# Graph attention with layer norm: sums of two tiles in the two column halves of TensorE

## The chip, the cores and the metric

One Trainium2 chip, all 8 cores, each running the same program on its own 512 of the 4096 rows. The metric is device time in microseconds of the slowest core. Within a core the engines are TensorE (PE; its weight loads are listed apart as PEld), VectorE (DVE), ScalarE (ACT), GpSimd (POOL) and SyncE (SP), each with a queue that it works off in order; they wait for one another on semaphores.

## The reference

```python
scores = (Wh @ a1)[:, None] + (We @ a2)[None, :]      # Wh = x @ W, We = entity_embs @ W
e = jnp.where(scores > 0, scores, ALPHA * scores)     # ALPHA = 0.2
e = jnp.where(adj > 0, e, NEG_BIG)                    # adj is 4096 x 4096
attention = softmax(e, axis=1)
h_prime = attention @ entity_embs + item_embs         # item_embs = x, 64 features
x = layernorm(x + elu(h_prime), axis=-1)
```

The softmax of a row runs over 4096 entities. Numerator and denominator are both sums over the entities: of prob times the 64 features, and of prob itself (the row sum).

## The kernel before

A core holds its 512 rows along the free axis and takes the 4096 entities in 32 tiles of 128 partitions. The tiles form four groups of 4, 4, 8 and 16 (`GROUPS`; the last starts at tile `LATE` = 16). The adjacency comes in seven loads issued by GpSimd, the fifth with 8 tiles, the others with 4.

A group is set up first. VectorE turns each load into a `wall` (L336), 0 or a huge number. TensorE counts on it (`count_levels`, L669), ScalarE makes `reached` from the counts (L531), TensorE makes `lev` and `top` from it (`level_row`, L681 to L687), ScalarE copies `lev` to `low_row` (L538), and VectorE makes `m_row` (`make_max`, L348), an upper bound of the scores of each row. `max_columns` (L703, L705) turns the change of that bound to columns, and ScalarE makes the factors `rescale` of it (L542), by which older sums are brought to the new bound.

Then each tile t goes through three steps. `m_wall` = m_row + wall: VectorE for the even tiles (L356; tiles 0 and 1, 16 and 17 as a pair in one instruction), GpSimd for the other odd ones (L303), and two DMAs issued by GpSimd that add into the wall for tiles 22, 24, 26 and 28, 30 (`add_by_dma`, L289). `z` (VectorE, L369) in a ring of 6 buffers. `prob` = exp(z + bias) (ScalarE, L574), 128x512 in float32, all 32 kept.

TensorE sums a tile with the 65 columns of `ent` (64 features and a column of ones) as weights and the 512 columns of prob moving (`sums`, L714), into one of two banks `numer` in turn by group, so that a group starts in the other bank while the last one is copied. In the last group the 512 columns are summed in two halves of 256 (`half_sums`, L726) into two banks; the second half of the last six tiles is put behind the first half of all of them, and the first half is turned in between. After a group ScalarE copies the 65x512 sums to SBUF (`copy_sums`, L548), TensorE transposes them in four chunks (`turn_sums`, L750), and VectorE adds them to `acc` (`take_sums`, L386), of which ScalarE has made a scaled copy (`scale_sums`, L558).

The order of every queue is written out by hand: at loop index t an engine does its own step of tile t (TensorE that of tile t - 1), and the constants ending in `_SLOT` say at which index the rest stands, copies at 6, 14, 20 (`COPY_SLOT`), turns at 8, 15, 22 (`TURN_SLOT`), counts of the last three loads at 8, 9, 10.

The end runs in two halves of 256 rows: copy (L596), turn (L738), `add_rows` (L408 to L415), exp (L601), `norm_rows` (L422 to L435), `scale_rows` (L442), and a DMA to the output.

Of the kernel before, what the change touches and what calls it, by code (L numbers as in the profile page):

```python
# [12 lines left out]
P = 128  # L13
# [23 lines left out]
COPY_SLOT = (6, 14, 20)  # L37
TURN_SLOT = (8, 15, 22)
# [8 lines left out]
HALF_TILES = 6  # L47
BY_DMA = ((22, 24, 26), (28, 30))
# [3 lines left out]
def gat_layernorm(nc, adj_t, x_t, x_rows, ent_rows, w_a, out):  # L52
# [24 lines left out]
    BY_DVE = [0] + list(range(2, TILES, 2))  # L77
    LATE = START[G - 1]
    PAIRED = (0, LATE)
    BY_POOL = [t for t in range(3, TILES, 2) if t - 1 not in PAIRED]  # L80
    DMA_OF = {t: k for k, tiles in enumerate(BY_DMA) for t in tiles}
    BY_DVE = [t for t in BY_DVE if t not in DMA_OF]
    assert all(t >= LATE + 4 for t in DMA_OF)
    HALF = LEVELS // 2
# [5 lines left out]
    with ExitStack() as ctx:  # L90
# [27 lines left out]
        numer_sb = sb("numer_sb", [FE, N_I], F32)  # L118

        ent = sb("ent", [P, TILES, FE], F32)  # L120
# [8 lines left out]
        ident = sb("ident", [P, P], F32)  # L129
        ident_bf = sb("ident_bf", [P, P], BF16)  # L130
# [49 lines left out]
        consts_made = sem("consts_made")  # L180
        x_less_made = sem("x_less_made")
# [39 lines left out]
        m_wall_by_pool = sem("m_wall_by_pool")  # L221
        m_wall_by_dma = [sem(f"m_wall_by_dma{k}") for k in range(len(BY_DMA))]
        z_made = sem("z_made")
        prob_made = sem("prob_made")
        sums_made = sem("sums_made")
# [20 lines left out]
        y_out_made = sem("y_out_made")  # L246

# [20 lines left out]
        def _(pool):  # L268
# [23 lines left out]
            for t in BY_POOL:  # L292
                if t == LATE + 3:
                    pool.wait_ge(m_wall_by_dve, BY_DVE.index(LATE) + 1)
                    add_by_dma(0)
                if t == LATE + 7:
                    add_by_dma(1)
                if t - 1 in DMA_OF:
                    pool.wait_ge(z_made, t - YR + 1)
                else:  # L300
                    pool.wait_ge(m_wall_by_dve, BY_DVE.index(t - 1) + 1)
                pool.wait_ge(walls_made, LOAD_OF[t] + 1)
                nc.gpsimd.tensor_tensor(m_wall[:, t % YR, :], m_row[:, GROUP_OF[t] % 2, :], tile_of(wall, t),  # L303
                                        ALU.add).then_inc(m_wall_by_pool, 1)

        @block.vector
        def _(dve):
# [43 lines left out]
            def add_walls(t):  # L351
                g = GROUP_OF[t]
                n = 2 if t in PAIRED else 1
# [6 lines left out]
            def make_z(t):  # L360
                if t >= ZR:
                    dve.wait_ge(prob_made, t - ZR + 1)
                if t in BY_POOL:
                    dve.wait_ge(m_wall_by_pool, BY_POOL.index(t) + 1)
                elif t in DMA_OF:
# [38 lines left out]
            def add_rows(n, bank):  # L404
# [3 lines left out]
                nc.vector.tensor_tensor(acc[:, part, :], bank[:, 0:CC * FE].rearrange("p (c f) -> p c f", f=FE),  # L408
# [105 lines left out]
            add_rows(1, lev)  # L514
# [5 lines left out]
        def _(act):  # L520
# [71 lines left out]
            def copy_last(n, bank):  # L592
                part = slice(n * CUT, (n + 1) * CUT)
                act.wait_ge(sums_made, G + n)
                act.wait_ge(sums_turned, G - 1)
                nc.scalar.copy(numer_sb[:, part], bank[0:FE, part]).then_inc(sums_copied, 1)  # L596
# [14 lines left out]
            copy_last(0, numer[(G - 1) % 2])  # L611
            exp_rows(0)
            copy_last(1, absent)
# [5 lines left out]
        def _(pe):  # L619
# [88 lines left out]

            def sums(t):
                g = GROUP_OF[t]  # L710
                if t == START[g] and g >= 2:
                    pe.wait_ge(sums_copied, g - 1)
                pe.wait_ge(prob_made, t + 1)
# [112 lines left out]
```

## Time and profile before

| what | value |
|---|---|
| median of 3 runs | 70.72 us (70.65 to 71.09) |
| the profiled execution | 70.44 us |
| span of its slowest core | 68.4 us (the 8 cores: 66.7 to 68.4) |
| busy in the span: TensorE, VectorE, ScalarE, GpSimd | 56.0, 50.8, 41.1, 23.3 us |

The span runs from the first to the last instruction of the core; 2.0 us of the profiled execution lie outside it. A float32 matmul shows as two records, each with its weight load. Records of TensorE overlap at their ends, since matmuls are pipelined, so the pace is read from start to start. The same holds to a lesser degree for the other engines.

### The profile page before, as it was taken

The numbers are of one execution on the slowest core, as the hardware profiler recorded it, in microseconds if no ns is written. First come the engines' busy times: TensorE is split into PE (matmuls) and PEld (weight loads), VectorE is DVE, ScalarE is ACT, GpSimd is POOL, SyncE is SP. The second block draws the span as 40 slices with busy tenths as digits, with TensorE's granted clock in tenths as the row PEclk, the third lists the DMA queues.
The fourth block names the chain that finished last, engine by engine and source line by source line (L and its number), as shares of the span: only waits on it lengthen the run. The fifth ranks groups of instructions, "written<-read, shape, count | busy, mean of one in ns | idle before, by whom it ended". The sixth has DMA issues, their size and how long they took to land.

```text
span 68.4 us, 932 instructions; the slowest of 8 cores (66.7 to 68.4 us)
## 1 busy us (share of the span) xinstructions
PE 56.0 (82%) x252; PEld 26.8 (39%) x254; DVE 50.8 (74%) x128; ACT 41.1 (60%) x104; POOL 23.3 (34%) x30
## 2 busy tenths in 40 slices
PE   2969999897989719899599999999999999991000
PEld 1247732232573113322246333355666663641000
DVE  3019796895959099979999948979775999268850
ACT  3400860974474608999986599529996799214220
POOL 5009930000006006606336600868999800000000
PEclk9999999999999999999999999999999999999955
DMA  0898899999999999899900000087180000000011
GB/s 0 184 253 178 155 101 163 139 163 151 175 180 177 192 153 192 141 187 180 189 7 0 0 0 0 0 126 104 23 131 10 0 0 0 0 0 0 0 43 38
DMA packets 2853, 6.38 MB, mean 93 GB/s; under 512 B 352, under 2 KB 1504, under 8 KB 2720
## 3 DMA queue, kind: packets, MB, share of 16 engines
q0 software_dynamic: 1680, 4.85, 45.4%
q1 hardware_dynamic: 1024, 1.21, 7.4%
q10 hardware_dynamic: 144, 0.27, 1.4%
q8 instruction: 2, 0.03, 0.2%
q14 instruction: 3, 0.02, 0.1%
HBM read 9.73 MB, written 0.13 MB: 144 GB/s over the span
## 4 chain that ended last, share of the span: by engine, by line
PE 40%; DMA 30%; DVE 9%; ACT 9%; issue 5%; POOL 3%; DVEq 0%; ACTq 0%
DMA adj<-adj_t 25%; PE numer L714 12%; PE numer L726 11%; PE absent L726 8%; PE absent L669 5%; DMA wa<-w_a 5%; ACT prob L574 4%; ACT thermo L525 3%; POOL adj L279 3%; PE turned L750 1%; DVE stats L430 1%; PE aux L633 1%; DVE z L369 1%; DVE m_row L348 1%; DVE h L415 1%
## 5 line engine op out<-in xcount | busy, mean ns | idle before, releaser
L303 POOL TENSOR_TENSOR m_wall<-m_row,wall 128x512 bf16<-128x512 bf16 x14 | 16.8, 1338 | 23.0 <-DVE m_wall L356 23.0
L574 ACT ACTIVATE prob<-z,s_bias 128x512 f32<-128x512 f32 x32 | 22.0, 717 | 4.3 <-DVE z L369 4.3
L369 DVE SCALAR_TENSOR_TENSOR z<-s1p,s_kink,m_wall 128x512 f32<-128x512 f32 x27 | 19.4, 747 | 1.1 <-POOL m_wall L303 0.9
L714 PE MATMUL numer<-prob,ent 128*65 128x512 f32 x32 | 15.6, 601 | 0.0
L726 PE MATMUL numer<-prob,ent 128*65 128x256 f32 x32 | 9.2, 383 | 0.0
L669 PE MATMUL absent<-wall,thermo 128*128 128x512 bf16 x31 | 7.9, 380 | 1.6 <-DVE wall L336 0.8
L726 PE MATMUL absent<-prob,ent 128*65 128x256 f32 x32 | 8.8, 379 | 0.0
L525 ACT ACTIVATE thermo<-steps_row,s_next 128x128 bf16<-128x128 bf16 x20 | 6.9, 391 | 2.3 <-DVE s_next L465 2.3
L336 DVE TENSOR_SCALAR wall<-adj 128x2048 bf16<-128x2048 bf16 (+1 forms) x7 | 5.4, 769 | 3.3 <-DMA adj<-adj_t 3.3
L622 PE MATMUL numer<-ones_bf 128*128 128x512 bf16 x14 | 5.9, 546 | 1.2 <-DVE eps L312 1.2
L714 PEld LDWEIGHTS numer<-prob,ent 128*65 128x65 f32 x32 | 3.9, 137 | 5.6 <-ACT prob L574 2.3
L627 PE MATMUL turned<-ent,ones 128*128 128x256 f32 x16 | 5.7, 507 | 0.0
L726 PEld LDWEIGHTS numer<-prob,ent 128*65 128x65 f32 x32 | 4.1, 137 | 3.5 <-ACT prob L574 1.2
L323 DVE TENSOR_TENSOR ent_wa<-ent,aux 128x640 f32<-128x640 f32 (+2 forms) x4 | 2.7, 680 | 3.6 <-PE aux L633 3.2
L356 DVE TENSOR_TENSOR m_wall<-m_row,wall 128x512 bf16<-128x512 bf16 (+1 forms) x11 | 5.2, 470 | 0.1
L726 PEld LDWEIGHTS absent<-prob,ent 128*65 128x65 f32 x32 | 4.3, 138 | 2.3
L563 ACT ACTIVATE ent_wa<-ent_wa 128x64 f32<-128x64 f32 x10 | 2.4, 243 | 4.7 <-DVE ent_wa L323 4.7
L279 POOL DMA_DIRECT2D adj<-adj_t x7 | 3.9, 584 | 3.6 <-PE aux L633 3.5
L669 PEld LDWEIGHTS absent<-wall,thermo 128*128 128x128 bf16 x32 | 2.7, 97 | 5.7 <-DVE wall L336 3.0
L627 PEld LDWEIGHTS turned<-ent,ones 128*128 128x128 f32 x16 | 4.2, 262 | 1.0
L531 ACT ACTIVATE reached<-absent,reach_col 128x512 bf16<-128x512 f32 x4 | 2.7, 682 | 2.5 <-PE absent L669 2.5
L348 DVE SCALAR_TENSOR_TENSOR m_row<-low_row,low_width,top 128x512 bf16<-128x512 f32 x4 | 3.0, 744 | 1.5 <-ACT low_row L538 1.0
(92 smaller groups left out, 57.8 us busy)
## 6 DMA issues: line engine op xcount, KB each, us to landing
adj<-adj_t POOLq DMA_DIRECT2D x6, 512.0 KB, 15.1
adj<-adj_t POOLq DMA_DIRECT2D x1, 1024.0 KB, 21.8
ent<-ent_rows SPq DMA_DIRECT2D x2, 325.0 KB, 4.9
wall<-m_row POOLq DMA_DIRECT2D x1, 384.0 KB, 4.7
ent<-ent_rows ACTq DMA_DIRECT2D x1, 260.0 KB, 3.2
wall<-m_row POOLq DMA_DIRECT2D x1, 256.0 KB, 3.8
ent<-ent_rows SPq DMA_DIRECT2D x1, 130.0 KB, 5.6
xt<-x_t SPq DMA_DIRECT2D x1, 128.0 KB, 5.5
```

The costliest lines, as they stand in the source:

```text
L279: pool.dma_start(tile_of(adj, LOAD_AT[v], LOADS[v]), tile_of(adj_t, LOAD_AT[v], LOADS[v])).then_inc(adj_loaded[v], 16)
L303: nc.gpsimd.tensor_tensor(m_wall[:, t % YR, :], m_row[:, GROUP_OF[t] % 2, :], tile_of(wall, t), ALU.add).then_inc(m_wall_by_pool, 1)
L336: nc.vector.tensor_scalar(tile_of(wall, LOAD_AT[v], LOADS[v]), tile_of(adj, LOAD_AT[v], LOADS[v]), 0.0, WALL, ALU.is_le, ALU.mult).then_in ...
L356: nc.vector.tensor_tensor(m_wall[:, t % YR:t % YR + n, :], m_row[:, g % 2, :].unsqueeze(1).to_broadcast([P, n, N_I]), tile_of(wall, t, n). ...
L369: nc.vector.scalar_tensor_tensor(out=z[:, t % ZR, :], in0=s1p[:, :], scalar=s2_kink[:, t:t + 1], in1=tile_of(wall, t) if t in DMA_OF else ...
L525: nc.scalar.activation(thermo[:, t, :], steps_row[:, :], ACT.Relu, bias=s2_next[:, t:t + 1], scale=-1.0).then_inc(thermo_by_act, 1)
L574: nc.scalar.activation(prob[:, t, :], z[:, t % ZR, :], ACT.Exp, bias=s2_bias[:, t:t + 1]).then_inc(prob_made, 1)
L622: nc.tensor.matmul(numer[1][:, :], ones_bf[:, :], ones_bf[:, :].unsqueeze(1).to_broadcast([P, N_I // P, P]), start=True, stop=True)
L627: nc.tensor.matmul(turned[:, 0:PER * F], ones[:, :], ent[:, n * PER:(n + 1) * PER, 0:F], start=n == 0, stop=n == NE - 1, skip_group_check= ...
L669: mm = nc.tensor.matmul(absent[:, :], thermo[:, n, :], tile_of(wall, n), start=n == 0, stop=n == START[g + 1] - 1, skip_group_check=True)
L714: mm = nc.tensor.matmul(numer[g % 2][0:FE, :], ent[:, t, :], prob[:, t, :], start=t == START[g], stop=t == START[g + 1] - 1)
L726: mm = nc.tensor.matmul(bank[0:FE, part], ent[:, t, :], prob[:, t, part], start=t == LATE, stop=t == TILES - 1)
```

## The change

The sums take two column halves of TensorE. The weights are now 64 columns, and a tile writes either partitions 0 to 63 or partitions 64 to 127 of a bank: an even tile's features go to the lower half, an odd tile's to the upper one. Each group uses two banks, one for each half of the 512 columns; in a bank columns 0 to 255 hold features, columns 256 to 511 row sums. The row sums come from matmuls with 64 columns of ones. For ten pairs of tiles (`SUMMED`) GpSimd adds the two tiles of prob first, in float32, and one such matmul for each half of the rows serves the pair (`weigh_pair`); for the other twelve tiles they run on prob itself (`sum_alone`).

Groups 0 to 2 all use the same two banks, and group 3 uses `absent` and `lev`. Copies are of 128x512, two for each group. The transposes become `fold_chunk`: per chunk of 128 rows one matmul against `fold` (two identities above each other, which adds the halves) and one of one column against 1/64. The walls of tiles 0 to 23 are made in pairs on VectorE, tiles 24 to 31 by two DMAs. The last six tiles are no longer split into two passes.

```diff
-COPY_SLOT = (6, 14, 20)
-TURN_SLOT = (8, 15, 22)
+COPY_SLOT = (5, 9, 18)
+TURN_SLOT = (6, 13, 20)
-HALF_TILES = 6
-BY_DMA = ((22, 24, 26), (28, 30))
+SUMMED = (4, 5, 6, 8, 9, 10, 11, 12, 13, 14)
+PAIR_SLOTS = 4
+BY_DMA = ((24, 25, 26, 27), (28, 29, 30, 31))
...
+        def banks_of(g):
+            return (absent, lev) if g == G - 1 else (numer[0], numer[1])
...
+            for k, q in enumerate(SUMMED):
+                if 2 * q == LATE:
                     pool.wait_ge(m_wall_by_dve, BY_DVE.index(LATE) + 1)
-                    add_by_dma(0)
...
+                    for n in range(len(BY_DMA)):
+                        add_by_dma(n)
+                if k >= PAIR_SLOTS:
+                    pool.wait_ge(pair_used, k - PAIR_SLOTS + 1)
+                pool.wait_ge(prob_made, 2 * q + 2)
+                nc.gpsimd.tensor_tensor(pair_sum(k), prob[:, 2 * q, :], prob[:, 2 * q + 1, :], ALU.add).then_inc(pair_made, 1)
...
             def copy_sums(g):
-                act.wait_ge(sums_made, g + 1)
                 if g >= 1:
                     act.wait_ge(sums_turned, g)
-                nc.scalar.copy(numer_sb[:, :], numer[g % 2][0:FE, :]).then_inc(sums_copied, 1)
+                for n in range(2):
+                    act.wait_ge(sums_made, 2 * g + n + 1)
+                    nc.scalar.copy(numer_sb[:, n, :], banks_of(g)[n][:, :]).then_inc(sums_copied, 1)
...
+            def add_up(at, n, half, col, weights, moving):
+                g = GROUP_OF[at]
+                out = banks_of(g)[n][half * F:(half + 1) * F, col * CUT:(col + 1) * CUT]
+                first = (g, n, half) not in begun
+                begun.add((g, n, half))
+                return nc.tensor.matmul(out, weights, moving[:, n * CUT:(n + 1) * CUT], start=first, stop=False, skip_group_check=True)
+
+            def numerator(t, n, half):
+                return add_up(t, n, half, 0, ent[:, t, :], prob[:, t, :])
+
+            def open_group(g):
+                if g == G - 1:
+                    pe.wait_ge(reached_made, G)
+                    pe.wait_ge(rescale_made, G - 1)
+                elif g >= 1:
+                    pe.wait_ge(sums_copied, 2 * g)
+
+            def sum_pair(t):
+                pe.wait_ge(prob_made, t + 2)
+                for n in range(2):
+                    numerator(t, n, 0)
+                    numerator(t + 1, n, 1)
+
+            def weigh_pair(q):
+                pe.wait_ge(pair_made, SUMMED.index(q) + 1)
+                k = SUMMED.index(q)
+                add_up(2 * q, q % 2, 0, 1, ones[:, 0:F], pair_sum(k))
+                add_up(2 * q, 1 - q % 2, 1, 1, ones[:, 0:F], pair_sum(k)).then_inc(pair_used, 1)
+
+            def sum_alone(t):
+                pe.wait_ge(prob_made, t + 1)
+                for n in range(2):
+                    if t % 2 == 0:
+                        numerator(t, n, 0)
+                        add_up(t, n, 1, 1, ones[:, 0:F], prob[:, t, :])
+                    else:
+                        add_up(t, n, 0, 1, ones[:, 0:F], prob[:, t, :])
+                        mm = numerator(t, n, 1)
+                        if t + 1 in START:
+                            mm.then_inc(sums_made, 1)
+
             def sums(t):
                 g = GROUP_OF[t]
...
+                q = t // 2
+                if t == START[g]:
+                    open_group(g)
+                if q in SUMMED:
+                    if t % 2 == 1:
+                        sum_pair(t - 1)
+                        if t > START[g] + 1 and q - 1 in SUMMED:
+                            weigh_pair(q - 1)
+                else:
+                    sum_alone(t)
+                    if t % 2 == 0 and t > START[g] and q - 1 in SUMMED:
+                        weigh_pair(q - 1)
+
+            def fold_chunk(bank, c):
+                n = c // CC
+                at = c % CC * P
+                nc.tensor.matmul(bank[:, c * FE:c * FE + F], numer_sb[:, n, at:at + P], fold[:, :], start=True, stop=True)
+                return nc.tensor.matmul(bank[:, c * FE + F:(c + 1) * FE], numer_sb[:, n, CUT + at:CUT + at + P], share[:, :],
+                                        start=True, stop=True)
...
-            for t in range(TILES - HALF_TILES, TILES):
-                half_sums(t, 0)
-            for t in range(TILES - HALF_TILES, TILES):
-                half_sums(t, 1)
-                if t == TILES - 4:
-                    turn_last(0, turned)
-            turn_last(1, lev)
+            turn_last(0, turned)
+            turn_last(1, top)
```

## Rows read from the trace of the kernel before

**Rows 1.** The page: busy tenths in 40 slices of the span, and TensorE's granted clock.
```profile
PE   2969999897989719899599999999999999991000
PEclk9999999999999999999999999999999999999955
```

**Rows 2.** The chain that ended last, its end: start us, us, engine, tile, line.
```profile
55.71 1.76 PE numer L726 x8
...
60.24 0.30 DVE acc L408
```

**Rows 3.** The timeline of all engines, the end: start us, us, instruction [idle before, releaser].
```profile
58.82 0.37 ACT L596 COPY numer_sb<-numer 65x256 f32<-65x256 f32 x1 [0.74 <-PE numer L726]
...
61.28 0.31 ACT L601 ACTIVATE eh<-h 128x128 f32<-128x128 f32 x1 [2.09 <-DVE h L415]
...
66.09 0.29 DVE L442 TENSOR_TENSOR y_out<-centered,rstd 128x128 f32<-128x128 f32 x1 [0.40 <-ACT rstd L609]
```

**Rows 4.** The timeline of TensorE: starts and durations, x the records merged.
```profile
28.43 2.99 PE L714 MATMUL numer<-prob,ent 128*65 128x512 f32 x6
...
33.18 1.90 PE L669 MATMUL absent<-wall,thermo 128*128 128x512 bf16 x8 [0.48 <-DVE wall L336]
...
40.81 4.49 PE L714 MATMUL numer<-prob,ent 128*65 128x512 f32 x10
...
45.48 0.17 PE L703 MATMUL lev<-ones_bf,m_row 1*128 1x1 bf16 x1
```

**Rows 5.** The timeline of ScalarE.
```profile
29.59 0.71 ACT L574 ACTIVATE prob<-z,s_bias 128x512 f32<-128x512 f32 x1
...
37.04 0.91 ACT L558 ACTIVATE scaled<-turned,rescale 128x65 f32<-128x65 f32 x4
...
39.30 0.69 ACT L531 ACTIVATE reached<-absent,reach_col 128x512 bf16<-128x512 f32 x1 [0.75 <-PE absent L669]
...
45.86 0.17 ACT L542 ACTIVATE rescale<-lev 128x4 f32<-128x4 f32 x1 [1.30 <-PE lev L705]
...
49.81 2.56 ACT L574 ACTIVATE prob<-z,s_bias 128x512 f32<-128x512 f32 x4
...
53.41 4.67 ACT L574 ACTIVATE prob<-z,s_bias 128x512 f32<-128x512 f32 x7 [1.04 <-DVE z L369]
```

**Rows 6.** Groups by line and form: count, busy us, mean ns of one, idle before.
```profile
L369 DVE SCALAR_TENSOR_TENSOR z<-s1p,s_kink,m_wall 128x512 f32<-128x512 f32 x27 | 19.3, 743 | 1.1 <-POOL m_wall L303 0.9
...
L356 DVE TENSOR_TENSOR m_wall<-m_row,wall 128x512 bf16<-128x512 bf16 x9 | 3.8, 417 | 0.1
...
L538 ACT COPY low_row<-lev 128x512 f32<-128x512 f32 x4 | 2.3, 573 | 0.6 <-PE lev L681 0.6
...
L356 DVE TENSOR_TENSOR m_wall<-m_row,wall 128x1024 bf16<-128x1024 bf16 x2 | 1.4, 692 | 0.1
```

**Rows 7.** The timeline of VectorE.
```profile
36.95 0.68 DVE L336 TENSOR_SCALAR wall<-adj 128x2048 bf16<-128x2048 bf16 x1
...
41.17 0.75 DVE L348 SCALAR_TENSOR_TENSOR m_row<-low_row,low_width,top 128x512 bf16<-128x512 f32 x1 [1.04 <-ACT low_row L538]
```

**Rows 8.** The timeline of TensorE's weight loads.
```profile
14.82 0.29 PEld L756 LDWEIGHTS s1p<-xt,wa_col 64*128 64x128 f32 x2 [0.42 <-issue]
...
45.13 0.27 PEld L750 LDWEIGHTS turned<-ident,numer_sb 65*128 65x128 f32 x3 [0.29 <-issue]
```

**Rows 9.** TensorE from 30.9 to 31.7 us: a change to weights of one row and back.
```profile
30.35 1.07 PE L714 MATMUL numer<-prob,ent 128*65 128x512 f32 x2
31.35 0.17 PE L703 MATMUL lev<-ones_bf,m_row 1*128 1x1 bf16 x1
...
31.54 0.16 PE L705 MATMUL lev<-minus_bf,m_row 1*128 1x1 bf16 x1
31.63 0.64 PE L714 MATMUL numer<-prob,ent 128*65 128x512 f32 x1
```

**Rows 10.** The timeline of GpSimd, late: five adds in a row.
```profile
48.31 6.05 POOL L303 TENSOR_TENSOR m_wall<-m_row,wall 128x512 bf16<-128x512 bf16 x5
```

More of the change, by code:

```diff
@@ L76, in gat_layernorm @@
     YR = 12
-    BY_DVE = [0] + list(range(2, TILES, 2))
     LATE = START[G - 1]
-    PAIRED = (0, LATE)
-    BY_POOL = [t for t in range(3, TILES, 2) if t - 1 not in PAIRED]
     DMA_OF = {t: k for k, tiles in enumerate(BY_DMA) for t in tiles}
-    BY_DVE = [t for t in BY_DVE if t not in DMA_OF]
+    BY_DVE = [t for t in range(0, TILES, 2) if t not in DMA_OF]
     assert all(t >= LATE + 4 for t in DMA_OF)
+    assert all(2 * q + 2 not in START for q in SUMMED)
+    SLOT = N_I // F
     HALF = LEVELS // 2
@@ L129, in gat_layernorm @@
         ident = sb("ident", [P, P], F32)
+        fold = sb("fold", [P, F], F32)
+        share = sb("share", [P, 1], F32)
         ident_bf = sb("ident_bf", [P, P], BF16)
@@ L312, in _ @@
             nc.vector.memset(eps[:, :], EPS).then_inc(consts_made, 1)
+            nc.vector.memset(share[:, :], 1.0 / F).then_inc(consts_made, 1)
             dve.wait_ge(ident_made, 1)
             nc.vector.tensor_copy(ident_bf[:, :], ident[:, :]).then_inc(ident_bf_made, 1)
+            nc.vector.tensor_tensor(fold[:, :], ident[:, 0:F], ident[:, F:2 * F], ALU.add).then_inc(fold_made, 1)
             def find_wa_col():
@@ L407, in add_rows @@
                 dve.wait_ge(evened, 1)
-                nc.vector.tensor_tensor(acc[:, part, :], bank[:, 0:CC * FE].rearrange("p (c f) -> p c f", f=FE),
+                nc.vector.tensor_tensor(acc[:, part, :], bank[:, n * CC * FE:(n + 1) * CC * FE].rearrange("p (c f) -> p c f", f=FE),
                                         scaled[:, part, :], ALU.add).then_inc(last_made, 1)
@@ L513, in _ @@
             norm_rows(0)
-            add_rows(1, lev)
+            add_rows(1, top)
             scale_rows(0)
@@ L591, in _, with copy_last @@
                         lay_levels(LEVELS_BY_ACT[EARLY_BY_ACT + n])
-            def copy_last(n, bank):
-                part = slice(n * CUT, (n + 1) * CUT)
-                act.wait_ge(sums_made, G + n)
+            def copy_last(n):
+                act.wait_ge(sums_made, 2 * (G - 1) + n + 1)
                 act.wait_ge(sums_turned, G - 1)
-                nc.scalar.copy(numer_sb[:, part], bank[0:FE, part]).then_inc(sums_copied, 1)
+                nc.scalar.copy(numer_sb[:, n, :], banks_of(G - 1)[n][:, :]).then_inc(sums_copied, 1)
             def exp_rows(n):
@@ L707, in max_columns @@
                 mm.then_inc(cols_mm, 1)
+            begun = set()
+            def add_up(at, n, half, col, weights, moving):
[6 more added lines that the diff above has]
+                return add_up(t, n, half, 0, ent[:, t, :], prob[:, t, :])
@@ L734, in turn_last @@
                 else:
-                    pe.wait_ge(rescale_made, G - 1)
-                for c in range(CC):
-                    at = n * CC + c
-                    mm = nc.tensor.transpose(bank[:, c * FE:(c + 1) * FE], numer_sb[:, at * P:(at + 1) * P], ident[0:FE, 0:FE])
+                    pe.wait_ge(m_made, G)
+                for c in range(n * CC, (n + 1) * CC):
+                    mm = fold_chunk(bank, c)
                 mm.then_inc(last_turned, 1)
             def turn_sums(g):
-                pe.wait_ge(sums_copied, g + 1)
+                pe.wait_ge(sums_copied, 2 * (g + 1))
                 if g == 0:
                     pe.wait_ge(ent_sum_made, 1)
+                    pe.wait_ge(fold_made, 1)
+                    pe.wait_ge(consts_made, 6)
                 elif g == 1:
@@ L764, in _ @@
                 add_entities(n)
-            for t in range(TILES - HALF_TILES + LAG):
+            for t in range(TILES + LAG):
                 for g in range(1, G):
@@ L803 @@
     rows = n_i // CORES
-    ent_rows = np.concatenate([ent, np.ones((n_j, 1), ent.dtype)], axis=1).reshape(n_j // 128, 128, f + 1).transpose(1, 0, 2)
+    ent_rows = ent.reshape(n_j // 128, 128, f).transpose(1, 0, 2)
     maps = []
```

58 lines of the change are left out of this document (15 added, 43 removed).

## The prediction

> **What bounds the kernel now.** I read the page's slices first: TensorE is nearly full from a third of the span to the end of the sums, at the upper of its two clock levels, 2.4 GHz [rows 1]. The chain of waits confirms it: its last third is sums [rows 2]. But TensorE is not alone. The timeline shows the last exp ending at 53.41 + 4.67 = 58.08 us [rows 5], and the sums of the first half of the rows ready for the copy at 58.82 [rows 3]: there TensorE is behind by one half tile only, and what it has put off (six tiles of the second half) runs beside the copy. The end is then serial on VectorE: first `acc` at 60.24 [rows 2], last `y_out` ended at 66.38 [rows 3], 6.14 us. So the time is set by three things: when the last maximum `m_row` is there (41.17, [rows 7]), how fast tiles pass from there, and what lies between the last exp and `acc`.
>
> **Prices.** A record of sums with 512 columns takes 0.43 us: (4.49 - 0.59)/9, the last one's full duration taken off [rows 4]; a tile has two records, so 0.86. The new matmuls have half the columns, 0.43 each. A matmul in the lower half and one in the upper half cost between 0.43 (side by side) and 0.86 (one after the other); no row shows two at once. I take 0.43: they share neither columns nor partitions, and weight loads already run beside matmuls. The Trainium skill, TensorEngine Tiling, section Key Properties, says that different tiles can work in parallel; no row here shows it for float32.
> - By this a tile in `sum_alone` costs 0.86 as before, a pair in `SUMMED` 0.86 + 0.43 = 1.29 with its row sums instead of 1.72. Ten pairs save 4.3 us.
> - **Folds.** A float32 matmul that is no transpose loads its weights twice. Two such loads of 128 columns take 0.29 us with 0.184 for one, so one starts 0.107 after the other; three loads of transposes take 0.27 with 0.142 for one, 0.064 apart [rows 8]. A chunk was one load, and is now four (two matmuls of two). With the short matmuls beside the loads, a turn of four chunks costs 16 x 0.107 = 1.71 instead of 4 x 0.064 = 0.25. Ends: 1.02 at 0.064 a load, 2.34 if the matmuls (64 and one columns, about 0.16 a chunk) don't hide. I take 1.71, as these loads are of the form with two passes. Three turns: +4.4, all of what the pairs save.
> - **Switching.** The sums' last record before L703 started at 30.35 + 1.07 - 0.59 = 30.83; the next could start at 31.26 and came at 31.35; back it took from 31.54 + 0.025 to 31.63 [rows 9]. So 0.08 for each change of weight shape. Before, the sums ran in the same shape as counts and turns; now about twelve changes are new on the path after 31.5. Ends 0 and 0.17. The Trainium skill, TensorEngine Tiling, section Key Properties, has it that a change of tiling mode drains TensorE; by that rule the 12 are due, without it the sum is 1.0 us less.
> - A copy of 512 columns takes 0.573 and the next can start 0.47 later, for 128 partitions as for 65 [rows 6]; so two cost 1.04 where one cost 0.57.
> - VectorE: a pair of walls costs 0.62 of its queue instead of 0.34 (0.692 and 0.417, each less the overlap of 0.075) [rows 6]. z passes at 0.66, exp at (2.56 - 0.72)/3 = 0.613 [rows 5]. GpSimd's add in bfloat16 takes 6.05/5 = 1.21 [rows 10]; in float32 it lies between that and double. I take 1.21, the same elements; beside pairs that pass at 1.29 that is hidden. The two DMAs (512 KB each) are issued right after tile 16's walls; z of tiles 24 and 28 comes over 6 and 9 us later, which hides them. Small new VectorE work at the start lies in a wait for the first matmul.
>
> **Walk, first stage: a new wait.** Groups 0 to 2 share two banks, so tile 4 waits for the copies of group 0. Exp of tile 5 started at 29.59 [rows 5]; three wider walls ahead of it, of which a DMA wait swallows one, make it about 29.85, its end in ScalarE's queue 30.46, the second copy is done at 31.5. TensorE has finished tile 3 at 29.5, so it stands 2 us. From 31.5 its queue reads: tiles 4 and 5, 1.72; turn 0, 1.71; columns 0.28; tile 6, 0.86; count of load 4, 8 x 0.216 = 1.73 (33.18 before, [rows 4]); tile 7, 0.86; three switches 0.25. That is 38.9. Only then can ScalarE copy group 1, and in its queue behind that copy stand exp of tiles 10, 11, `scaled`, exp 12 and `reached` of the last group: copies done at 39.65, + 1.23 + 0.79 + 0.61 = 42.3, where `reached` started at 39.30 [rows 5]. The walls are no cause: the last load is built at 38.1 instead of 36.95 [rows 7], before its count at about 40. The last m_row: 41.17 + 3.0 = 44.2.
>
> **Second stage.** TensorE took up its sums 1.51 after `reached` began [rows 4, 5], now at 43.8. Then: pair 10 and 11, 1.29; turn 1, 1.71; pair 12 and 13, 1.29; tile 14 with a pair's row sums, 1.29; switches 0.24. The columns for `rescale` come at 49.6 (45.48 before, [rows 4]) and ScalarE waits for them again (as it does for 1.30 now, [rows 5]): exp of tile 17 starts at 50.1. Two exps 1.23, two copies 0.94, exp 19 0.61: 52.9. Pair 18, 19 on TensorE ends at 54.2, turn 2 and two switches at 56.1, five pairs 6.45: 62.55; tile 30 with row sums 1.29, first half of tile 31 0.43: 64.3. ScalarE would be done earlier: 52.9 + scaled 0.96 + 12 x 0.613 = 61.2; VectorE, which waits for turn 2, too (56.6 + 7 x 0.66 = 61.2, its exp at 61.9). TensorE is the bound again, without the deferred half tiles.
>
> **End.** Last result 0.2, copy 0.57, 8 loads of the fold 0.86, starts and result 0.4: `acc` at 66.3, 6.1 us after 60.24. The second half's copy still stands behind exp of the first (61.28, [rows 3]) and its fold is 0.7 longer, of which VectorE's 0.3 slack hides a part: +0.4. The sum: 6.5 us on the profiled execution's 70.44, 76.9 us. That execution is 0.3 below the median of the runs, within their spread.
>
> **Rivals.**
> - **Folds as cheap as transposes**, waits as walked: three turns 1.46 less each, the last half turns 0.6 and 0.35: 71.6 us. For it: matmuls of such length are nowhere in the trace. Against it: the loads at 0.107 are.
> - **Not slower.** The wait for the banks doesn't reach the last maximum and folds cost 0.25 a turn. Then m_row stays at 41.17, the columns come at 40.81 + 3.87 + 0.25 + 0.24 = 45.2 and exp 17 at 45.6. If TensorE keeps ScalarE's pace (1.23 a pair), the last exp ends at 45.6 + 11.15 = 56.75, the first half is summed at 57.2 and `acc` comes 1.4 later, at 58.6: 68.8 us. If pairs take 1.29 and tile 30 its row sums, `acc` is at 60.2: 70.4 us. It decides at `reached` starting before 39.8. For it: GpSimd no longer stands in front of z, and ScalarE has slack. Against it: the copy's place in the queues.
> - **The halves run one after the other.** All sums from tile 4 double their share: 4 tiles x 0.86, eight of the later pairs 1.29 each and the rest 1.7 + 1.3: some 17 more, 94 us. For it: a record took 0.43 with 65 columns, as with 128.
> - **GpSimd becomes the bound** with adds of 2.4 in float32: seven adds from 50.8, after exp 17, end at 67.6 instead of the 63.3 at which tile 30 needs the last: +4.2 less what TensorE has been ahead by, about +3.5: 80.4 us.
>
> **Chances.** Forecast 0.55, cheap folds 0.13, not slower 0.19 (0.12 at 68.8, 0.07 at 70.4), one after the other 0.06, GpSimd 0.07. A measurement of this kernel can tell about 1% from no change. Faster 0.12, same 0.07, slower 0.81. The forecast with its own bounds (folds 1.02 to 2.34: 0.7 less or 0.63 more three times and the half turns, so -2.8 to +2.5) spans 74.1 to 79.4. The range goes down to 70.4, with cheap folds and no change, and up to 80.5 with GpSimd; 68.8 and 94 stay out, 0.18.
>
> **What would show it.** TensorE idle for about 2 us ahead of tile 4, ended by ScalarE's copy; ScalarE's copy of group 1 waiting for tile 7; `reached` near 42.3; the turns at 1.7 us; two sums records starting 0.2 apart in one stretch of 0.43 for a tile's half. Wrong would be a `reached` at 39 to 40, turns under 1 us, or TensorE waiting for exp in the last ten tiles.

## The result, and the profile after

The changed kernel takes 79.71 us in the median (79.28 to 80.04), the kernel before, timed beside it, 70.75 (70.65 to 71.09). The ratio is 1.126, with an interval of 1.118 to 1.135: slower, as forecast, by 9 us instead of 6.5. Ratios use only executions in which neither die ran longer at a lower clock than the other (three of the four here). The profiled execution is one of 79.28 us with a span of 77.5 (8 cores: 74.6 to 77.5).

The page of the changed kernel, busy tenths of TensorE in 40 slices and the granted clock:

```profile
PE   3829989596889387199999789999599999836100
PEclk9999999999999999999999999999999999997555
```

Against [rows 1] TensorE has a gap in the seventeenth slice (the 1) and is less full in the second half. The clock is at 2.4 GHz up to the last slices, so it is not what made the sums later. TensorE's timeline shows the gap:

```profile
30.71 0.38 PE L723 MATMUL numer<-prob,ent 128*64 128x256 f32 x1
32.78 0.43 PE L723 MATMUL numer<-prob,ent 128*64 128x256 f32 x1 [1.69 <-ACT numer_sb L556]
32.79 0.43 PE L723 MATMUL numer<-prob,ones 128*64 128x256 f32 x1
33.05 0.38 PE L723 MATMUL numer<-prob,ent 128*64 128x256 f32 x1
...
33.26 0.38 PE L723 MATMUL numer<-prob,ent 128*64 128x256 f32 x1
...
34.35 0.38 PE L723 MATMUL numer<-prob,ent 128*64 128x256 f32 x1
34.66 0.44 PE L777 MATMUL turned<-fold,numer_sb 128*128 128x64 f32 x2
...
35.12 0.41 PE L777 MATMUL turned<-fold,numer_sb 128*128 128x64 f32 x2
...
36.02 0.41 PE L777 MATMUL turned<-fold,numer_sb 128*128 128x64 f32 x2
...
36.81 0.43 PE L723 MATMUL numer<-prob,ent 128*64 128x256 f32 x1
...
37.08 0.38 PE L723 MATMUL numer<-prob,ent 128*64 128x256 f32 x1
```

Four readings. TensorE stands 1.69 us ahead of tile 4, and ScalarE's copy ends the wait. The records of the two column halves start 0.01 apart (32.78 and 32.79) and the next two follow 0.21 later: they run side by side. A chunk of the fold takes 0.45 (34.66 to 35.12, 36.02 three chunks after 34.66), four of them 1.81. And a change of weight shape costs 0.10 (34.35 + 0.21 to 34.66). The first record of sums behind a break has 0.26 to 0.27 to the next instead of 0.21, so 0.05 more: after a change of shape (36.81 to 37.08), and just as much after the wait, where the shape had not changed (32.78 to 33.05, then 33.26).

ScalarE, the same kernel:

```profile
31.06 0.71 ACT L582 ACTIVATE prob<-z,s_bias 128x512 f32<-128x512 f32 x1
31.67 1.05 ACT L556 COPY numer_sb<-numer 128x512 f32<-128x512 f32 x2
...
40.42 1.07 ACT L556 COPY numer_sb<-numer 128x512 f32<-128x512 f32 x2 [3.32 <-PE numer L723]
...
44.01 0.71 ACT L538 ACTIVATE reached<-absent,reach_col 128x512 bf16<-128x512 f32 x1
...
52.06 0.17 ACT L549 ACTIVATE rescale<-lev 128x4 f32<-128x4 f32 x1 [2.77 <-PE lev L712]
...
66.88 0.58 ACT L603 COPY numer_sb<-absent 128x512 f32<-128x512 f32 x1 [2.57 <-PE absent L723]
```

The second copy waits 3.32 us for tile 7, and `reached` stands behind it at 44.01 where it was at 39.30 [rows 5]. ScalarE then waits 2.77 for the columns, and at the end 2.57 for TensorE.

**A common point of time.** The cores differ by up to 2.7 us in when they come to exp of tile 5 (the row at 31.06; 29.59 before, [rows 5]). From there on they agree: in seven of the eight the copy of group 0 starts 0.61 later (0.78 in the eighth; before: 1.80 later, with a further exp between), and in all eight `reached` follows that copy by 12.33 to 12.36 and the first `acc` by 36.93 to 36.96. The same holds for the kernel before (`acc` 28.84 to 28.86 after the copy in all eight). So the table counts from the start of exp 5, and differences of 0.1 us can be read in it, which the run times cannot tell.

| us after exp of tile 5 | `reached` of the last group | last `m_row` | last `rescale` | copy of the first half | first `acc` |
|---|---|---|---|---|---|
| before | 9.71 | 11.58 | 16.27 | 29.23 | 30.65 |
| after | 12.95 | 14.84 | 21.00 | 35.82 | 37.55 |
| fold_as_transpose | 11.47 | 13.36 | 18.04 | 31.71 | 32.72 |
| own_banks, both runs | 11.56 | 13.45 | 19.61 | 34.43 | 36.16 |
| turns_moved | 12.94 | 15.75 | 19.90 | 33.95 | 35.67 |
| cols_early | 12.94 | 14.83 | 18.25 | 35.03 | 36.76 |
| end_in_halves | 12.95 | 14.83 | 21.00 | 34.96 | 36.69 |
| ent_65 | 12.95 | 14.84 | 21.00 | 35.82 | 37.54 |
| no_pair_sums | 13.11 | 15.07 | 21.67 | 38.11 | 39.83 |
| after_mended | 12.95 | 15.76 | 19.06 | 34.03 | 35.75 |
| before_walls | 10.04 | 11.90 | 16.59 | 29.55 | 30.97 |
| before_cols | 9.71 | 11.57 | 14.87 | 29.23 | 31.51 |
| before_cols6 | 9.71 | 11.58 | 14.88 | 29.24 | 30.65 |

By it, the 9.16 us by which the last `y_out` of the profiled core ends later (75.54 against 66.38) are: 1.47 up to exp 5, 3.24 up to `reached`, 3.66 from there to `acc`, 0.79 behind it.

The end of the same kernel, TensorE and VectorE:

```profile
68.61 0.29 DVE L415 TENSOR_TENSOR acc<-turned,scaled 128x130 f32<-128x130 f32 x1 [3.03 <-PE turned L778]
...
70.49 0.44 PE L777 MATMUL top<-fold,numer_sb 128*128 128x64 f32 x2 [1.92 <-ACT numer_sb L603]
...
71.01 0.67 PE L777 MATMUL top<-fold,numer_sb 128*128 128x64 f32 x2
...
72.04 0.29 DVE L415 TENSOR_TENSOR acc<-top,scaled 128x130 f32<-128x130 f32 x1 [0.70 <-PE top L778]
...
75.25 0.29 DVE L449 TENSOR_TENSOR y_out<-centered,rstd 128x128 f32<-128x128 f32 x1 [0.40 <-ACT rstd L616]
```

Ahead of the second fold TensorE stands 1.92 us, and in its midst the granted clock falls to 1.2 GHz: two records of the fold that took 0.44 together take 0.67. In four of the eight cores the clock held until the fold was through, and there the first `acc` to the end is 6.48 us; in two it fell on the fold's last records (6.53 and 6.60), in this core in the midst (6.93), and in one it was at 1.2 GHz from the fold's first record (7.29). Before, it is 6.14 to 6.15 in all eight.

### The profile page after: what moved, and what is told of

It is laid out like the page before. It is cut to its first block, busy times and chain, and to the rows that moved or that the text cites. A ratio compares the mean times of both kernels' runs of the same rounds, so it can differ in the third digit from the quotient of the medians.

```text
span 77.5 us, 1261 instructions; the slowest of 8 cores (74.6 to 77.5 us)
## 1 busy us (share of the span) xinstructions
PE 59.0 (76%) x418; PEld 35.1 (45%) x422; DVE 54.4 (70%) x131; ACT 42.9 (55%) x107; POOL 21.1 (27%) x26
## 2 busy tenths in 40 slices
DMA packets 3238, 6.78 MB, mean 87 GB/s; under 512 B 352, under 2 KB 1888, under 8 KB 3104
## 4 chain that ended last, share of the span: by engine, by line
PE 38%; DMA 27%; ACT 15%; DVE 7%; issue 6%; POOL 2%; DVEq 0%; ACTq 0%
DMA adj<-adj_t 22%; PE numer L723 10%; PE absent L723 7%; DMA wa<-w_a 6%; PE lev L723 6%; PE turned L777 6%; ACT prob L582 5%; ACT numer_sb L556 4%; PE turned L778 3%; POOL adj L290 2%; PE absent L676 2%; ACT numer_sb L603 2%; ACT thermo L532 1%; PE top L777 1%; ACT reached L538 1%
## 5 line engine op out<-in xcount | busy, mean ns | idle before, releaser
L311 POOL TENSOR_TENSOR ent_wa<-prob 128x512 f32<-128x512 f32 x10 | 13.6, 1361 | 36.7 <-ACT prob L582 36.7
L723 PE MATMUL numer<-prob,ent 128*64 128x256 f32 x64 | 13.7, 390 | 1.7 <-ACT numer_sb L556 1.7
L723 PE MATMUL numer<-prob,ones 128*64 128x256 f32 x40 | 10.5, 389 | 0.0
L723 PEld LDWEIGHTS numer<-prob,ent 128*64 128x64 f32 x64 | 6.3, 136 | 4.8 <-ACT numer_sb L556 2.1
L365 DVE TENSOR_TENSOR m_wall<-m_row,wall 128x1024 bf16<-128x1024 bf16 x12 | 8.2, 687 | 0.1
L723 PE MATMUL absent<-prob,ent 128*64 128x256 f32 x32 | 5.6, 388 | 1.0 <-ACT prob L582 1.0
L777 PE MATMUL turned<-fold,numer_sb 128*128 128x64 f32 x28 | 5.9, 292 | 0.3 <-ACT numer_sb L603 0.3
L723 PEld LDWEIGHTS numer<-prob,ones 128*64 128x64 f32 x40 | 4.8, 136 | 2.1 <-issue 0.8
L376 DVE SCALAR_TENSOR_TENSOR z<-s1p,s_kink,wall 128x512 f32<-128x512 f32 x8 | 5.4, 742 | 0.0
L723 PE MATMUL lev<-prob,ent 128*64 128x256 f32 x32 | 5.4, 379 | 0.0
```

What stands on the lines that cost most here:

```text
L311: nc.gpsimd.tensor_tensor(pair_sum(k), prob[:, 2 * q, :], prob[:, 2 * q + 1, :], ALU.add).then_inc(pair_made, 1)
L365: nc.vector.tensor_tensor(m_wall[:, t % YR:t % YR + n, :], m_row[:, g % 2, :].unsqueeze(1).to_broadcast([P, n, N_I]), tile_of(wall, t, n). ...
L376: nc.vector.scalar_tensor_tensor(out=z[:, t % ZR, :], in0=s1p[:, :], scalar=s2_kink[:, t:t + 1], in1=tile_of(wall, t) if t in DMA_OF else ...
L723: return nc.tensor.matmul(out, weights, moving[:, n * CUT:(n + 1) * CUT], start=first, stop=False, skip_group_check=True)
L777: nc.tensor.matmul(bank[:, c * FE:c * FE + F], numer_sb[:, n, at:at + P], fold[:, :], start=True, stop=True)
```

## The experiments

"Relative to exp 5" means the table above. Ratios are to the kernel before on the same chip; the changed kernel has 1.126.

**fold_as_transpose**: the folds as cheap transposes, all else as changed.

```diff
 def fold_chunk(bank, c):
-    nc.tensor.matmul(bank[:, c * FE:c * FE + F], numer_sb[:, n, at:at + P], fold[:, :], ...)
-    return nc.tensor.matmul(bank[:, c * FE + F:(c + 1) * FE], numer_sb[:, n, CUT + at:CUT + at + P], share[:, :], ...)
+    return nc.tensor.transpose(bank[:, c * FE:(c + 1) * FE], numer_sb[0:FE, n, CUT + at:CUT + at + P], ident[0:FE, 0:FE])
```

> The changed kernel with one transpose of 65 rows per chunk in place of the two matmuls of the fold, so the turns sum up nothing and the output is not the reference's (the reciprocal is taken of a constant, to keep it finite); waits and all other work stand. Theory A (TensorE's queue is the path from tile 4 to the end, and a turn of four chunks costs 1.8 us of it): turns 0, 1 and 2 fall from 1.8 to about 0.3, the last half turns by 0.7 and 0.3, in all 5.5 us less: 74.2 us. Rival B (the wait for the shared banks and ScalarE's queue set the pace, turns are mostly beside them): less than 2 us gained, 78 us.

74.08 us, ratio 1.044 (1.034 to 1.054): theory A. TensorE's timeline, and then, of the changed kernel at the same place, TensorE and its weight loads:

```profile
45.08 0.46 PE L779 MATMUL turned<-ident,numer_sb 65*128 65x65 f32 x4
45.47 1.08 PE L725 MATMUL numer<-prob,ent 128*64 128x256 f32 x8
```

```profile
47.06 0.43 PE L777 MATMUL turned<-fold,numer_sb 128*128 128x64 f32 x2
...
48.93 1.08 PE L723 MATMUL numer<-prob,ent 128*64 128x256 f32 x8
```

```profile
47.05 0.30 PEld L777 LDWEIGHTS turned<-fold,numer_sb 128*128 128x128 f32 x2 [0.38 <-issue]
47.27 0.30 PEld L778 LDWEIGHTS turned<-share,numer_sb 128*128 128x128 f32 x2
```

The turn with its change back takes 0.39 us, where the changed kernel takes 1.87 (47.06 to 48.93). There two loads start every 0.22 (47.05, 47.27), one every 0.11, whether the matmul behind them moves 64 columns or one: the loads set the fold's pace. Relative to exp 5, `reached` comes 1.48 earlier, `rescale` 2.96, the copy of the first half 4.11, `acc` 4.83, and `acc` to the end is back at 6.15 in all cores. The folds are the largest part of the loss. Turns 0 and 1 lie on the path in full (1.48 each), turn 2 with 1.15, the fold of the first half with 0.72.

**own_banks** and **own_banks_again**: without row sums until tile 16 a group needs one bank, and tile 4 waits for no copy.

```diff
-    return add_up(t, n, half, 0, ent[:, t, :], prob[:, t, :])
+    return add_up(t, n, half, 0, ent[:, t, :] if t >= LATE else ones[:, 0:F], prob[:, t, :])
...
+    out = numer[g % 2][half * F:(half + 1) * F, n * CUT:(n + 1) * CUT]    # groups 0 to 2
...
-    elif g >= 1:
-        pe.wait_ge(sums_copied, 2 * g)
+    elif g >= 2:
+        pe.wait_ge(sums_copied, 2 * (g - 1))
```

> The changed kernel with groups 0 to 2 each in one bank, in turn, so that no group waits for the copies of the one before it; for this their row sums are added onto the features' columns (same matmuls, same copies, wrong sums, ones as weights; the reciprocal is taken of a constant). Each copy now waits for both halves of the rows, 0.4 us more. Theory A (the wait of tile 4 for the copies of group 0, about 2 us, goes down the whole queue of TensorE): tile 4 starts 1.7 to 2 us earlier against the load wa, and 1.3 to 1.7 us are gained: about 78.2 us where the changed kernel gives 79.7. Rival B (that time is lost again before the last maximum, because the walls or ScalarE are later anyway): under 0.5 us gained.

> As own_banks: until tile 16 no row sums, so that groups 0 and 2 use one bank and group 1 the other, and tile 4 waits for no copy. Part of the computation, the row sums of tiles 0 to 15, is left out. Timed again because its first timing left no interval. Theory A (the wait of tile 4 for the banks moved the last maximum by the time it took, about 1.7 us): 78.6 us or less beside a kernel before of 71.3, ratio 1.10 or less, and reached of the last group 1.5 us nearer to the first matmul than in the changed kernel (38.7 us after it). Theory B (what follows, turn 0, tile 6, the counts, tile 7 and the copy of group 1 behind it, sets the last maximum, and a TensorE that is early there only waits for exp): reached 38.2 to 38.7 us after the first matmul, ratio 1.11 to 1.125.

The first timing gave 78.82 us beside 71.32 and no interval; the second 78.00 beside 70.73, ratio 1.102 (1.096 to 1.109), between what the theories had named. The traces of both decide it, TensorE and ScalarE of the second run:

```profile
29.63 2.91 PE L730 MATMUL numer<-prob,ones 128*64 128x256 f32 x24
...
31.31 1.05 ACT L558 COPY numer_sb<-numer 128x512 f32<-128x512 f32 x2
...
38.66 1.07 ACT L558 COPY numer_sb<-numer 128x512 f32<-128x512 f32 x2 [2.03 <-PE numer L730]
...
42.26 0.72 ACT L540 ACTIVATE reached<-absent,reach_col 128x512 bf16<-128x512 f32 x1
```

Tiles 3, 4 and 5 are one unbroken stretch. The copy of group 1 follows that of group 0 by 7.35 instead of 8.75, `reached` comes 1.39 earlier relative to exp 5, and 1.39 is still there at `acc` in 15 of the 16 cores: theory A in kind. The 1.39 is a lower bound of what the wait costs: tile 7 starts 1.82 earlier relative to exp 5 (6.78 instead of 8.60), but the copies of this run wait for both halves of the rows, the changed kernel's first one only for the first half, 0.43 sooner. The measure that the second expectation named, the distance from the first matmul, was a bad one: between it and exp 5 the cores drift by more than the effect (this run has `reached` 37.86 after it, the first run 38.67, the changed kernel 38.72).

**turns_moved**: turns at index 10 and 18 instead of 13 and 20.

```diff
-TURN_SLOT = (6, 13, 20)
+TURN_SLOT = (6, 10, 18)
```

> The changed kernel with turns 1 and 2 at loop indices 10 and 18 instead of 13 and 20, where TensorE stands idle (0.8 us ahead of the last level row, 1.0 us ahead of pair 18 and 19). Theory A (TensorE's queue is the path): the idle times are filled, 1.4 us less: 78.3 us; the exp of tile 17 about 0.9 us earlier. Rival B (ScalarE sets the pace after the maximum): the later maximum costs as much as is won, 79.7 us or more.

77.95 us, ratio 1.095 (1.088 to 1.103). ScalarE:

```profile
51.22 0.17 ACT L549 ACTIVATE rescale<-lev 128x4 f32<-128x4 f32 x1 [0.76 <-PE lev L712]
...
55.04 7.54 ACT L582 ACTIVATE prob<-z,s_bias 128x512 f32<-128x512 f32 x12
```

The wait for the columns shrinks from 2.77 to 0.76 and 12 exps run in one stretch. The last maximum is 0.91 later, as turn 1 now stands ahead of the level row, and `acc` is still 1.88 earlier: theory A, by more than it had said.

**cols_early**: the columns at index 14 instead of 16, so one tile and a pair's row sums sooner.

```diff
-COLS_SLOT = (-1, 3, 7, 16)
+COLS_SLOT = (-1, 3, 7, 14)
```

> The changed kernel with the columns for the last rescale at loop index 14 instead of 16, so right behind turn 1. ScalarE then waits 2.7 us less before exp 17. Theory A (TensorE's queue is the path, ScalarE's wait only shows it): only TensorE's 1.0 us wait for exp 19 goes: 78.7 us. Rival B (ScalarE's pace from exp 17 on sets the end): 2.7 us gained, 77.0 us.

78.95 us, ratio 1.109 (1.102 to 1.116). `rescale` is 2.75 earlier, `acc` only 0.79: ScalarE next waits 1.65 us for TensorE, at the copy of group 2. Theory A.

**ent_65**: the entity rows keep their 65th column, which the sums leave aside.

```diff
-ent = sb("ent", [P, TILES, F], F32)
+ent = sb("ent", [P, TILES, FE], F32)
-return add_up(t, n, half, 0, ent[:, t, :], prob[:, t, :])
+return add_up(t, n, half, 0, ent[:, t, 0:F], prob[:, t, :])
```

> The changed kernel with the entity rows kept 65 wide in memory and in SBUF as before, the 65th column unused. All cores of the changed kernel had the first small load wa landed about 1 us later than before (first matmul at 4.6 to 5.4 us, before 3.7 to 4.2). Theory A (the 64-wide rows of ent make that load late): first matmul back at about 4.0 us, 1.0 us less in all: 78.7 us. Rival B (it is the longer program or something else): no change, 79.7 us.

78.98 us, ratio 1.108 (1.100 to 1.116). It goes back to two rows, the issue of the small load `wa` in the changed kernel, and then in the kernel before (KB, us to landing):

```profile
wa<-w_a SPq DMA_DIRECT2D x1, 16.5 KB, 4.5
```

```profile
wa<-w_a SPq DMA_DIRECT2D x1, 16.5 KB, 3.2
```

`wa` is the first load that the first matmul waits for, and nothing about it was changed; what was changed is `ent_rows`, issued right behind it, now in rows of 8192 bytes in place of 8320. The first matmul of the eight cores comes at 4.60 to 5.38 (median 5.05) in the changed kernel, 3.71 to 4.22 (median 4.00) before, and 3.88 to 4.72 (median 4.24) with the 65th column. Exp 5 comes 0.63 earlier in the median; behind it the table has nothing that differs. So all of its gain lies in the start. The landing is clear of the spread: the median of the first matmul is 4.54 to 5.34 in the eight traces with rows of 8192 bytes, 4.00 to 4.24 in the six with the wider rows. The 0.63 at exp 5 is less so: changed kernels with the narrow rows have it at 29.74 (fold_as_transpose) to 30.91 in the median, the two with the wide rows at 29.76 and 29.45.

**no_pair_sums**: row sums on prob itself for all tiles, no adds on GpSimd.

```diff
-SUMMED = (4, 5, 6, 8, 9, 10, 11, 12, 13, 14)
+SUMMED = ()
```

> The changed kernel without GpSimd's sums of pairs: all tiles take their row sums on TensorE. Theory A (each of the ten pairs costs 0.43 us more of a queue that is the path): 4.0 us more less the 1.0 us that TensorE waits for exp 19: 82.5 to 84 us. Rival B (the changed kernel's loss comes from GpSimd, by holding VectorE up or by late pair sums): no more than 80 us, or faster.

82.38 us, ratio 1.155 (1.146 to 1.164), `acc` 2.28 later: theory A, just under its low end. Ten pairs take 4.3 us off TensorE, but only 2.3 off the path. The rest went into waits for work that ScalarE has to do in any case, such as these of the changed kernel (TensorE's waits: us in total, times, longest; then its timeline at tile 18):

```profile
PE lev L688 <- ACT reached L538: 0.8, 1, 0.8
...
55.09 0.65 PE L723 MATMUL absent<-prob,ent 128*64 128x256 f32 x4 [1.02 <-ACT prob L582]
```

Without the adds TensorE doesn't wait for that exp.

**end_in_halves**: the last six tiles in two passes again, the fold of the first half between them.

```diff
+for n in range(2):
+    for t in range(TILES - HALF_TILES, TILES - 2, 2):
+        numerator(t, n, 0)
+        numerator(t + 1, n, 1)
+        if n == 1 and t == TILES - HALF_TILES:
+            turn_last(0, turned)
...
+    # then the row sums of pairs 12 to 14, tile 30, tile 31, of half n
```

> The changed kernel with the last six tiles again summed for the first half of the rows, then for the second, the first half's fold in between. Theory A (the end hangs on TensorE's backlog when the last exp ends, 2.6 us): acc of the first half 1.5 to 1.8 us earlier, 1.5 us gained: 78.2 us. Rival B (ScalarE's and VectorE's serial end hides it): under 0.5 us.

79.43 us, ratio 1.116 (1.108 to 1.123). The chain of its slowest core:

```profile
66.59 0.59 ACT numer_sb L604
67.23 0.43 PE turned L778 x2
68.28 2.32 PE lev L724 x18
70.63 0.59 ACT numer_sb L604
71.27 0.43 PE top L778 x2
72.36 0.30 DVE acc L416
```

The first `acc` is 0.86 earlier relative to exp 5, the last `y_out` ends 0.19 later than in the four cores of the changed kernel whose clock held (43.62 against 43.43 after the copy of group 0), and 0.25 and 0.61 earlier than in the two where the clock fell within the second fold or ahead of it: the second half's sums stand behind the first fold, and the second copy behind them. The gain was given back by a new wait; neither theory had that, B is nearer. What is left is the clock: the second fold follows sums after 0.67 us instead of 1.92, and runs at 2.4 GHz in all eight cores.

**before_walls**: the kernel before with the change's walls alone (pairs on VectorE, tiles 24 to 31 by two DMAs).

```diff
-BY_DMA = ((22, 24, 26), (28, 30))
+BY_DMA = ((24, 25, 26, 27), (28, 29, 30, 31))
-n = 2 if t in PAIRED else 1
+n = 2
```

> The kernel before with only the walls changed: tiles 0 to 23 in pairs on VectorE, 24 to 31 by two DMAs, GpSimd adds nothing. Theory A (VectorE was not the path ahead of the last maximum and wins its 0.9 us wait for GpSimd behind it, while TensorE stays the bound): 70.2 to 71.0 us. Rival B (VectorE, with 3.3 us more wall adds, becomes the path): 72 us or more.

71.88 us beside 71.31, ratio 1.0055 (1.0011 to 1.0099). Neither: no gain, and a small cost. Exp 5 is 0.3 later in the median, `reached` another 0.33, which stays so up to `acc`, and `acc` to the end takes 6.51 instead of 6.14 in all cores, as VectorE stands 0.47 us ahead of its last `y`, with its inputs there. The cause of that last wait is open; the changed kernel doesn't have it. The walls of the change are not where most of its time went.

**after_mended**: the four edits turns_moved, cols_early, ent_65 and end_in_halves together.

> The changed kernel with four of its places put right together: turns at index 10 and 18, columns at index 14, entity rows kept 65 wide, and the last six tiles summed in two passes, the first half of the rows first. Theory A (the extra time is the sum of separate costs, each at its place, with the dear folds left over): of the 80.3 us that the changed kernel takes beside a kernel before of 71.3, the turns give back 2.2, the first load 1.3, the columns 1.2, the end in halves 0.8, less some overlap between turns and columns: 75 to 76 us, ratio 1.055 to 1.07. It stays slower than the kernel before, because the 16 weight loads of each fold are still there. Theory B (all of these shift the same wait, which the next one takes over): no more than the best single edit gave, 77.5 to 78 us, ratio 1.09.

77.11 us beside 70.73, ratio 1.095 (1.089 to 1.101), the ratio of turns_moved alone: theory B. ScalarE, and TensorE's last wait:

```profile
53.48 0.72 ACT L583 ACTIVATE prob<-z,s_bias 128x512 f32<-128x512 f32 x1 [1.04 <-DVE z L377]
54.11 1.05 ACT L567 ACTIVATE scaled<-acc,rescale 128x65 f32<-128x65 f32 x4
55.07 7.97 ACT L583 ACTIVATE prob<-z,s_bias 128x512 f32<-128x512 f32 x12
...
63.18 0.43 PE L724 MATMUL absent<-ent_wa,ones 128*64 128x256 f32 x1 [0.33 <-POOL ent_wa L312]
```

`rescale` is 0.84 earlier than in turns_moved relative to exp 5, but exp 19 then waits 1.04 for z, the stretch of 12 exps takes 7.97 instead of 7.54, and at the end TensorE waits for exp and for GpSimd. With the turns moved, TensorE no longer sets the pace of the last tiles, and at `acc`, 35.75 after exp 5, nothing is won over the 35.67 of turns_moved: VectorE and GpSimd take it up. Behind `acc` the end in halves takes 7.55 where turns_moved has 6.48 to 7.30. What ent_65 gives up to exp 5 (29.45 in the median, turns_moved 30.77) is given back there. So theory B has the size right and only part of the reason: the start's gain was a separate one.

**before_cols** and **before_cols6**: the kernel before with the columns at 14, with eight and with six tiles in two passes, in search of a version faster than both.

```diff
-COLS_SLOT = (-1, 3, 7, 16)
+COLS_SLOT = (-1, 3, 7, 14)
-HALF_TILES = 6
+HALF_TILES = 8     # in before_cols alone
```

> The kernel before, with the columns for rescale at index 14 instead of 16 and eight instead of six tiles in the two last passes. Theory A (the 1.30 us that ScalarE waits for the columns holds up the last exp, and with more half tiles put off the sums of the first half follow exp): the last exp and acc come up to 1 us earlier, 70.3 to 70.9 us beside 71.3, ratio 0.985 to 0.995. Theory B (TensorE's queue, full from 31 us to the end of the second half, sets the end): the ratio is 1.00 within 0.4%, and ScalarE waits for TensorE or VectorE in another place instead.

> The kernel before, with the columns for rescale at index 14 instead of 16 and nothing else. Theory A (the wait for the columns holds up the last exp): ratio 0.985 to 0.995, as before_cols. Theory B (the order of the sums decides): the first half of the rows is summed no earlier than before, and the ratio is 1.00 within 0.4%.

before_cols6 has a ratio of 0.999 (0.996 to 1.002), before_cols 1.015 (1.010 to 1.020). ScalarE in before_cols6:

```profile
44.51 0.15 ACT L542 ACTIVATE rescale<-lev 128x4 f32<-128x4 f32 x1
...
47.51 0.72 ACT L574 ACTIVATE prob<-z,s_bias 128x512 f32<-128x512 f32 x1 [1.56 <-DVE z L369]
...
58.87 0.37 ACT L596 COPY numer_sb<-numer 65x256 f32<-65x256 f32 x1 [0.74 <-PE numer L726]
```

The wait of 1.30 for the columns is gone and one of 1.56 for z has come; the first half is copied at the same time after exp 5 (29.24 against 29.23). Theory B. In before_cols the copy is where it was and `acc` 0.86 later, which is what two more half tiles (2 x 0.43) ahead of the first turn take. No version here is faster than the kernel before.

## Why the prediction was right, and where it was not

Direction and most mechanisms held; the start did not, nor did the end in the cores whose clock fell, and the size was 2.8 us short. The forecast with its own bounds reached 79.4 us; the measured 79.71 lies above that, in a stretch that the range had only for GpSimd as the bound, which didn't come. That it lies in the range is luck. In the profiled core the walk is 2.7 short: 1.21 up to exp 5, 1.10 from there to `acc`, 0.39 behind it. Relative to exp 5 its walk had `reached` at 12.45 (measured 12.95), the columns at 19.75 (20.62) and `acc` at 36.45 (37.55).

- **Side by side.** Held: 0.01 between the starts, 0.43 for a tile's half, 1.29 for a pair with its row sums. The rival of 94 us fell.
- **The new wait for the banks.** Held: 1.69 idle ahead of tile 4 where 2 was said, ended by the named copy, and at least 1.39 of it reaches `acc` (own_banks).
- **The copy of group 1 ahead of `reached`.** Held: `reached` starts 3.59 after the copies do. The forecast had it 2.65 after their end at 39.65, and 0.94 for the two, the same. The rival "not slower" had to have `reached` before 39.8; it was 44.01.
- **Folds.** The mechanism held, with 1.81 a turn instead of 1.71: four chunks of 0.45, not 0.43. That is 0.3 for three turns. Cheap folds, the rival of 71.6, fell; with folds really made cheap the kernel takes 74.08.
- **Changes of shape, a mis-sized term.** The sum had 0.08 for each of twelve. Measured are 0.10 on the way out, 0.07 to 0.10 on the way back, and 0.05 more at the first record behind it: 0.22 to 0.25 for there and back instead of 0.16, for six of these 0.4 to 0.5 more, so twelve changes cost 1.3 to 1.5 and not 1.0. With the folds it makes 0.7 to 0.8 of the 1.1 that the walk was short between exp 5 and `acc`; the rest is open.
- **The start, a step that failed.** The walk moved exp 5 from 29.59 to 29.85, for wider walls. It was at 31.06. The narrower `ent_rows` was costed at nothing, and the landing of `wa`, 1.3 us later, was not looked for. By ent_65 it is worth 0.63 of the 1.33 by which the median core comes later to exp 5 (30.39 against 29.06); before_walls has 0.3 for the walls, in agreement with the 0.26 forecast. The 0.63 is itself near the spread of such medians. The remaining 0.4 is of the size by which such medians differ from run to run, and stays open. Why `wa` lands later beside rows of 8192 bytes is open as well.
- **The end, right in four cores.** +0.4 was forecast for `acc` to the end, and 0.34 (6.48 against 6.14) is what cores with the clock held show; with cheap folds it is gone (6.15). In the profiled core it was 0.79: the fall of the clock within the second fold wasn't in the sum, though [rows 1] has the last slices at the lower level already.
- **GpSimd.** Held: 1.27 for an add in float32, 1.21 said, and TensorE never waits for one in the changed kernel. The rival of 80.4 us gave nearly the measured time for a reason that isn't there: without any adds the kernel is slower (no_pair_sums).
- **Walls by VectorE and DMA.** The 0.26 up to exp 5 held (0.3 in before_walls). That they cost nothing more ahead of `reached` isn't so in the kernel before, where it is 0.33; no run shows whether it is hidden in the changed kernel.

The balance "the pairs save what the folds cost" (4.3 against 4.4) was right for TensorE's queue and wrong for the path. Taken out one by one, the folds give 4.83 at `acc`, the pairs 2.28. Turns 0 and 1 stand in front of waits of ScalarE and count in full, turn 2 with three quarters; nearly half of what pairs save falls where TensorE waits anyway. With cheap folds, and with what the pairs save, `acc` is still 2.07 later relative to exp 5 than before (32.72 against 30.65). The banks alone give 1.39 to 1.82 where the folds are dear; how the 2.07 divides among banks, walls, changes of shape, wider copies and the end is not shown.

## What to carry to other kernels

Splitting TensorE in column halves pays for the sums and is charged again where the halves are joined: count the weight loads of the joining matmuls, and ask who waits behind each of them. Before moving slots about, make the costly instruction cheap in one test: placing turns, columns and passes better gave 1.9 us at best and did not add up, the form of the fold alone 4.8. To compare two traces of a kernel on several cores, find the instruction from which all cores keep the same distances; from there tenths of a microsecond can be read, where run times differ by one per cent.

## What the runs showed of the hardware

- Float32 matmuls of 64 columns of weights in the two column halves run side by side, with starts 0.01 us apart, a change from them to weights of 128 columns costs 0.10, and the way back 0.07 to 0.10. In the kernel before, a change from 128 columns of weights to 65 costs nothing (28.21 to 28.43, 0.22, as from one record of the 128 to the next). The Trainium skill, TensorEngine Tiling (Array Packing), section Key Properties, states the drain at a change of mode; the trace agrees, and gives it this price.
- VectorE and GpSimd held each other up in two places of the changed kernel. GpSimd, and then VectorE at the end of the changed kernel:

```profile
37.02 2.10 POOL L311 TENSOR_TENSOR ent_wa<-prob 128x512 f32<-128x512 f32 x1 [26.54 <-ACT prob L582]
42.80 1.27 POOL L311 TENSOR_TENSOR ent_wa<-prob 128x512 f32<-128x512 f32 x1 [3.67 <-ACT prob L582]
...
60.50 3.92 POOL L311 TENSOR_TENSOR ent_wa<-prob 128x512 f32<-128x512 f32 x3 [0.64 <-ACT prob L582]
```

```profile
58.86 4.69 DVE L376 SCALAR_TENSOR_TENSOR z<-s1p,s_kink,wall 128x512 f32<-128x512 f32 x7
63.47 1.23 DVE L399 TENSOR_TENSOR scaled<-acc,rescale 128x260 f32<-128x260 f32 x1
64.63 0.42 DVE L404 TENSOR_TENSOR uniform<-bare,ent_sum 128x260 f32<-128x260 f32 x1
```

`scaled` takes 1.23 us, its successor of the same shape 0.42; it ends 0.28 after GpSimd's last add (60.50 + 3.92 = 64.42). The seven z beside the adds keep their pace; one of their operands, s1p, is in PSUM. GpSimd's first add took 2.10, beside a wall and an m_wall on VectorE. The Trainium skill, SBUF — State Buffer, section SBUF: two separate sides, has it that the two engines share a pair of ports as an exclusive lock, also against a VectorE instruction with two inputs in SBUF; the rows agree. The slow `scaled` lay in front of a wait of 3.03 us, and cost nothing.
- TensorE's granted clock fell to 1.2 GHz within the second fold or ahead of it in two of the eight cores of the changed kernel, and on the fold's last records in two more, after a wait of 1.92 us ahead of it; two records of the fold went from 0.44 to 0.67. In end_in_halves and after_mended, where TensorE sums between the folds and waits 0.67 ahead of the second, it stayed at 2.4 GHz through the fold in all 16 cores.
